# Expert tiles: finished column numbers in the tables, a tile's middle layer in one bank, first products two tiles ahead

### Which function is being tuned?

```
h = relu(xt @ W1[e] + b1[e])     # 128 -> 512 (first mixture) or 256 (second)
y = h @ W2[e] + b2[e]            # back to 128
out[t] += gate[t, e] * y
```

### What was edited?

The tables hold, for each tile, column numbers that are used as they are: the offset of the second weights and of the kept block for TensorE, the offset of the staged weights and of the block's place for VectorE. An engine loads the 16 words of 8 tiles at the head of the 8; the unpacking arithmetic is gone, and a few more VectorE instructions on one partition write the tables. A tile's hidden chunks stay in one PSUM bank of four (2 + u % 4) and in one of four SBUF places. ScalarE rectifies all chunks of even tiles, VectorE all of odd ones. First products run two tiles ahead of second products, turns three. The first mixture keeps 32 blocks where it kept 16. Some small tiles move into another buffer to make room.

```diff
         def expert_vector(dve, c, me):
...
             def rectify(u):
                 w = ring.w1[u % U]
-                for k in range(half, c.HC):
-                    last = v.tensor_scalar(ring.hid[u % 2][:, 128 * k:128 * k + 128], ps[:, 4 + u % 2, 128 * k:128 * k + 128],
+                for k in range(c.HC):
+                    last = v.tensor_scalar(ring.hid[u % 4][:, 128 * k:128 * k + 128], ps[:, 2 + u % 4, 128 * k:128 * k + 128],
                                            w[:, hid + k:hid + k + 1], 0.0, ALU.add, ALU.max)
                 last.then_inc(S(p + "hid_dve"), 1)
...
-            def tiles(first_tile, count, turns):
+            def tiles(first_tile, half, count, turns, end):
+                w1, kept = words(first_tile + 3, count)
                 for u in range(count):
                     if u < turns:
-                        dve.wait_ge(S(p + "turned"), first_tile + (u + 3))
-                        turn(u, first_tile + (u + 2))
-                    if u == 0:
-                        experts = tile_experts(dve, c, first_tile + 3, count)
-                    dve.wait_ge(S(p + "hid_filled"), first_tile + (u + 4))
-                    rectify(u + 1)
-                    stage(experts[u], u + 3)
+                        dve.wait_ge(S(p + "turned"), first_tile + (u + 4))
+                        turn(u + 3, kept[u])
+                    if u % 2 and u + 2 < end:
+                        dve.wait_ge(S(p + "hid_filled"), first_tile + (u + 3))
+                        rectify(u + 2)
+                    if u + 3 < end:
+                        if u % 2:
+                            dve.wait_ge(S(p + "hid_act"), half + (u + 1) // 2)
+                        stage(w1[u], u + 3)
...
         def expert_scalar(act, c):
...
-            def tiles(first_tile, count):
+            def tiles(first_tile, count, end):
                 for u in range(count):
-                    act.wait_ge(S(p + "hid_filled"), first_tile + (u + 4))
-                    rectify(u + 1)
-                    act.wait_ge(S(p + "res_filled"), first_tile + (u + 3))
+                    if u % 2 == 0 and u + 2 < end:
+                        act.wait_ge(S(p + "hid_filled"), first_tile + (u + 3))
+                        rectify(u + 2)
+                    act.wait_ge(S(p + "res_filled"), first_tile + (u + 1))
...
         def expert_tensor(pe, c):
...
-            def tiles(first_tile, count, turns):
+            def tiles(first_tile, half, count, turns, end):
+                w2, kept = words(first_tile, count)
                 for u in range(count):
                     if u < turns:
-                        pe.wait_ge(S(p + f"row_ld{(u + 2) % RING}"), (first_tile + (u + 2) // RING * RING) * (16 // RING) + 16)
-                        turn(u + 2)
-                        pe.wait_ge(S(p + "blocks_in"), first_tile + (u + 2))
-                    if u == 0:
-                        experts = tile_experts(pe, c, first_tile, count + 1)
-                        if turns == 0:
-                            pe.wait_ge(S(p + "blocks_in"), c.blocks)
-                    pe.wait_ge(S(p + "w1_ready"), first_tile + (u + 4))
-                    first(u + 1, first_tile + (u + 1) - experts[u + 1])
-                    pe.wait_ge(S(p + "hid_dve"), first_tile + (u + 3))
-                    pe.wait_ge(S(p + "hid_act"), first_tile + (u + 3))
-                    second(experts[u], u)
+                        pe.wait_ge(S(p + f"row_ld{(u + 3) % RING}"), (first_tile + (u + 3) // RING * RING) * (16 // RING) + 16)
+                        turn(u + 3)
+                        pe.wait_ge(S(p + "blocks_in"), first_tile + (u + 3))
+                    if u == turns:
+                        pe.wait_ge(S(p + "blocks_in"), c.blocks)
+                    if u + 2 < end:
+                        pe.wait_ge(S(p + "w1_ready"), first_tile + (u + 3))
+                        first(u + 2, kept[u])
+                    pe.wait_ge(S(p + ("hid_dve" if u % 2 else "hid_act")), half + (u // 2 + 1))
+                    pe.wait_ge(S(p + "res_ready"), first_tile + (u + 1))
+                    second(w2[u], u)
```

The words come from this function, which replaces the unpacking:

```diff
+        def pairs_of(engine, table, tau, n, top_a, top_b):
+
+            _, words = nc.values_load_multi_w_load_instructions(
+                table[0:1, bass.ds(tau * 2, 2 * n)], engines=[engine], min_val=0, max_val=max(top_a, top_b),
...
+            return [within(w, top_a) for w in words[0::2]], [within(w, top_b) for w in words[1::2]]
```

More of the change, by code:

```diff
@@ L50, in __init__ @@
         self.tiles = self.blocks + self.E - 1
-        self.full = (self.blocks - 2) // RING
+        self.full = (self.blocks - 3) // RING
         self.banks = self.E * NT // 512 or 1
@@ L64 @@
 BIGC = FFN[1].w2_at + FFN[1].E * 256
-TAB = FFN[1].tiles + 16
+TAB = FFN[1].tiles + 8
 HOLD = 128
 SPAN = 16384
-KEEP = {0: 16, 1: 67}
+KEEP = {0: 32, 1: 67}
 def ap(t, offset, dims):
@@ L186, in tower_kernel @@
         val32 = early[0:NT, 256:256 + R]
-        idsT = sb("idsT", [128, NT], I32)
-        valT = sb("valT", [R, NT])
+        idsT = cst[:, 296:296 + NT].bitcast(I32)
+        valT = cst[0:R, 264:264 + NT]
         aside = big[:, NC * GM + 160:NC * GM + 1760]
@@ L201, in tower_kernel @@
         ssm5 = early[0:NC, 384:384 + 10 * NS].rearrange("c (q r n) -> c q r n", q=5, r=2)
-        dskip = sb("dskip", [KA, NC])
+        dskip = cst[0:KA, 232:232 + NC]
         sp5 = early[:, 1024:1024 + 5 * NC].rearrange("p (q c) -> p q c", q=5)
@@ L205, in tower_kernel @@
         alpha = sb("alpha", [128, 5])
-        itI = sb("itI", [128, KA + KB], I32)
-        itF = sb("itF", [128, KA + KB])
+        itI = cst[:, 136:136 + KA + KB].bitcast(I32)
+        itF = cst[:, 184:184 + KA + KB]
         bias3, part3, rest3 = (early[0:3, 1248 + 264 * n:1248 + 264 * n + 264] for n in range(3))
@@ L215, in tower_kernel @@
         kk = big[0:KA, 9728:9728 + 2 * NC * KB].rearrange("p (c l) -> p c l", c=NC)
-        ltri = sb("ltri", [128, 2, 128], BF16)
+        ltri = sb("ltri", [128, 128], BF16)
         onesb = sb("onesb", [128, 128], BF16)
@@ L229, in tower_kernel @@
         b1r = sb("b1r", [128, 2, 128])
-        table = [sb(f"table{f}", [1, TAB], I32) for f in (0, 1)]
+        tile_table = sb("tile_table", [1, 2 * TAB], I32)
+        stage_table = sb("stage_table", [1, 2 * TAB], I32)
         place = [sb("place", [128, 4, NT], I32)] * 2
@@ L357, in take @@
                     return r
-                self.blocks = wide[:, 0:128 * KEEP[c.n]].rearrange("p (k t) -> p k t", t=128)
+                self.blocks = wide[:, 0:128 * KEEP[c.n]]
                 self.w1 = take(U, c.wcols)
                 o = max(o, 2 * NT * D)
-                self.rows, self.hid = take(RING, 128), take(2, 128 * c.HC)
+                self.rows, self.hid = take(RING, 128), take(2 if c.n else 4, 128 * c.HC)
+                if c.n:
+                    self.hid += [cst[:, 128 + 256 * n:384 + 256 * n] for n in range(2)]
                 self.res = take(RING, 128)
@@ L397, in weight_loads, with within @@
             return c.E // (8 if c.n else 4) + (W2_EARLY if c.n else 8)
[L399 to L413, removed]
+        def pairs_of(engine, table, tau, n, top_a, top_b):
+            _, words = nc.values_load_multi_w_load_instructions(
+                table[0:1, bass.ds(tau * 2, 2 * n)], engines=[engine], min_val=0, max_val=max(top_a, top_b),
+                skip_runtime_bounds_check_because="the tables hold clipped numbers of experts and places in the ring")
+            def within(word, top):
+                return nc.s_assert_within(word, 0, top, skip_runtime_bounds_check_because="the tables hold clipped numbers")
+            return [within(w, top_a) for w in words[0::2]], [within(w, top_b) for w in words[1::2]]
         def store_rows(sp, c):
@@ L449, in expert_dma @@
                 sp.wait_ge(S(p + f"res_st{u}"), 16 * (c.tiles // RING + (u < rest) + 1))
-            sp.wait_ge(S(p + "w1_ready"), c.tiles + 5)
-            sp.wait_ge(S(p + "hid_dve"), c.tiles + 3)
-            sp.wait_ge(S(p + "hid_act"), c.tiles + 3)
+            sp.wait_ge(S(p + "w1_ready"), c.tiles)
+            sp.wait_ge(S(p + "hid_dve"), c.tiles // 2)
+            sp.wait_ge(S(p + "hid_act"), c.tiles // 2)
             sp.sem_inc(S(p + "results_in"), 1)
@@ L458, in expert_vector, with stage @@
             p, ring, v = f"f{c.n}_", Ring(c), nc.vector
-            w1v = big[:, c.w1_at:c.w1_at + c.E * c.wcols].rearrange("p (e w) -> p e w", e=c.E)
-            half = c.HC // 2
+            w1v = big[:, c.w1_at:c.w1_at + c.E * c.wcols]
             hid = 128 * c.HC
[L463 to L468, removed]
+            def stage(w1, u):
+                v.tensor_copy(ring.w1[u % U], w1v[:, bass.ds(w1, c.wcols)]).then_inc(S(p + "w1_ready"), 1)
@@ L470, in rectify, with turn, words @@
+            def turn(u, kept):
+                v.tensor_copy(ring.blocks[:, bass.ds(kept, 128)], ps[:, u % 2, 0:128]).then_inc(S(p + "blocks_in"), 1)
+            def words(tau, n):
```

(135 more changed lines are left out.)

### Where does the old version spend its time?

How to read it: one execution, slowest core, us unless ns; L and a number is a source line. 1 busy time by engine, 2 the same in 40 slices (tenths; PEclk the granted TensorE clock), 3 DMA queues, 4 the chain that set the end, 5 groups by cost and what they waited for, 6 DMA issues and landing times.

```text
span 1239.3 us, 19132 instructions
## 1 busy us (share of the span) xinstructions
PE 741.1 (60%) x4620; PEld 574.2 (46%) x4621; DVE 765.7 (62%) x2153; ACT 413.3 (33%) x1123; POOL 533.4 (43%) x563
## 2 busy tenths in 40 slices
PE   0206965779999458778597313588888888541000
PEld 0105354669999324434255201376676777431000
DVE  6995275756666348888766799665665544633332
ACT  2364150624444233433103306544444444200000
POOL 7872000344441464672100005776666200377776
PEclk9657985559999656666665755599999999755555
DMA  2390049112221277566400404033333211122222
GB/s 68 112 394 1 1 146 334 71 29 66 66 68 44 54 154 144 114 143 131 76 0 1 130 0 140 18 99 86 93 85 87 71 51 51 43 61 70 62 66 62
DMA packets 107822, 108.12 MB, mean 87 GB/s; under 512 B 15875, under 2 KB 94274, under 8 KB 107522
## 3 DMA queue, kind: packets, MB, share of 16 engines
q1 hardware_dynamic: 94524, 80.48, 23.6%
q0 software_dynamic: 13248, 27.06, 8.6%
HBM read 76.08 MB, written 31.38 MB: 87 GB/s over the span
## 4 chain that ended last, share of the span: by engine, by line
PE 46%; DVE 28%; issue 8%; POOL 7%; DMA 5%; ACT 4%; DVEq 1%; SPq 1%; POOLq 0%; ACTq 0%
PE ps L551 16%; PE ps L557 11%; POOL wide L798 7%; DVE wide L1180 6%; PE ps L1746 3%; DMA wide<-results,place 3%; DVE bnst L852 3%; DVE wide L1075 2%; PE ps L1916 2%; ACT wide L1544 2%; PE ps L546 2%; PE ps L2006 2%; PE ps L1957 1%; DVE mv L855 1%; PE ps L1737 1%
## 5 line engine op out<-in xcount | busy, mean ns | idle before, releaser
L798 POOL DMA_INDIRECT wide<-results,place x192 | 185.1, 964 | 188.7 <-SPq L454 132.4
L551 PE MATMUL ps<-wide 128*128 (+1 forms) x1324 | 212.5, 293 | 47.9 <-DVE wide L467 21.0
L777 POOL DMA_INDIRECT wide<-xrows,holder x188 | 179.3, 954 | 130.2 <-PE ps L546 106.8
L551 PEld LDWEIGHTS ps<-wide 128*128 128x128 f32 x1324 | 170.9, 194 | 82.3 <-issue 73.1
L557 PE MATMUL ps<-big,wide 128*128 x1312 | 190.0, 276 | 0.0
L473 DVE TENSOR_SCALAR wide<-ps,wide 128x128 f32<-128x128 f32 x331 | 109.5, 348 | 123.7 <-PE ps L551 123.4
L518 ACT ACTIVATE wide<-ps,wide 128x128 f32<-128x128 f32 x331 | 114.1, 367 | 214.5 <-PE ps L551 214.5
L557 PEld LDWEIGHTS ps<-big,wide 128*128 128x128 f32 x1312 | 168.6, 193 | 0.0
L1180 DVE TENSOR_REDUCE wide<-ps 125x3 f32<-125x1500 f32 (+1 forms) x96 | 143.7, 1540 | 40.2 <-PE ps L1746 39.5
L1159 DVE SCALAR_TENSOR_TENSOR h<-wide,gate,h 125x128 f32<-125x128 f32 x152 | 52.7, 352 | 125.4 <-DMA wide<-results,place 123.5
L1746 PE MATMUL ps<-big 97*125 97x500 bf16 x256 | 104.9, 545 | 40.5 <-DVE wide L1180 33.6
(11 more groups left out here) (348 smaller groups left out, 1089.5 us busy)
## 6 DMA issues: line engine op xcount, KB each, us to landing
results<-wide SPq DMA_DIRECT2D x129, 128.0 KB, 1.8
big<-kappa SPq DMA_DIRECT2D x8, 1750.0 KB, 20.9
big<-parts SPq DMA_DIRECT2D x96, 125.0 KB, 5.3
big<-in_L_ffn_W_dram SPq DMA_DIRECT2D x10, 1024.0 KB, 9.4
big<-in_L_ffn_W_dram SPq DMA_DIRECT2D x64, 128.0 KB, 2.7
parts<-wide SPq DMA_DIRECT2D x24, 250.0 KB, 3.1
xrows<-wide SPq DMA_DIRECT2D x2, 1792.0 KB
wide<-results,place POOLq DMA_INDIRECT x192, 2.5
```

The source lines that it names most:

```text
L551: last = t.matmul(ps[:, (2 if k < c.HC // 2 else 4) + u % 2, 128 * k:128 * k + 128], ring.w1[u % U][:, 128 * k:128 * k + 128], turned, sta ...
L777: gp.indirect_dma_start(ring.rows[j % RING], None, xrows[:, :], bass.IndirectOffsetOnAxis(ap=holder[:, j:j + 1], axis=0)).then_inc(S(q + f ...
L798: gp.indirect_dma_start(got[n % 8], None, results[f][:, :], bass.IndirectOffsetOnAxis(ap=place[f][:, k, t:t + 1], axis=0)).then_inc(S(f"go ...
```

### What were the times without the change?

| what | before |
|---|---|
| median of 3 runs | 1241.78 us |
| profiled execution, its own time | 1241.13 us |
| span of its trace | 1239.3 us |
| TensorE busy (products) | 741.1 us, 60% |
| TensorE busy (weight loads) | 574.2 us, 46% |
| VectorE busy | 765.7 us, 62% |
| ScalarE busy | 413.3 us, 33% |
| GpSimd busy | 533.4 us, 43% |
| chain that ended last | TensorE 46%, VectorE 28%, issue 8%, GpSimd 7% |
| of it, first products (L551) and second products (L557) | 16% and 11% |

### What was predicted before the run?

Both tile stages bound the kernel, paced by VectorE's rectifying and weight copy: second mixture 267 us (4 less), first 164 (14 more), tables under 1; sum +10, so 1252 us, 8 times in 10 between 1226 and 1275.

### What happened to the run time?

Change in run time: +12.0%.

The changed kernel takes 1391.67 us (median of 10 runs, 1389.01 to 1395.9) against 1242.22 us for the kernel before (10 runs): a ratio of 1.1198, 95% interval 1.1179 to 1.1216. It is 149 us slower. The profiled execution's span is 1385.9 us, 146.6 more than before.

The account below looks back on a forecast made before the run.

Parts of the forecast that it names:

- the heads of the eights: Start of each eight tiles, second mixture: loading 16 words instead of one adds some 10 us to the pairs' 257.
- the pairs of tiles of the second mixture: Two successive tiles there: 1.7 + 1.03 = 2.73 us a pair, so 94 pairs take 257 us.
- the rest of 1.64 us: TensorE's wait for register work at the head of each eight, second mixture, kernel before; the change removes most of that arithmetic.
- The knot on VectorE: Weight copy for tile u+3 waits behind rectifying odd tile u+2: every second tile 1.7 us instead of 1.03, second mixture.
- The strongest way to the other side: VectorE's copy overlaps rectifying, heads cost nothing: second mixture drops 25 us, first stays, 1217 us; faster by over 0.3%: chance 0.27.

### Why was the prediction wrong?

Forecast: 1252 us, 10 slower; measured: 1391.67 us, 149 slower. The direction was right and one of its reasons held, but the size is far off.

- **The main cause of the outcome, and the step that failed: the heads of the eights.** At the head of each eight tiles an engine now loads 16 table words where it loaded one. The forecast's sum had 257 us for the pairs of tiles of the second mixture and put 10 us on top for all its heads, 0.4 us for each of 24; for the heads of the first mixture it put nothing. It took the rest of 1.64 us that stood there before for register work, most of which would go, and no row that it used priced a load of 16 words. On VectorE that load takes 3.8 us (35 loads, median 3.809), where one word took 0.306. VectorE starts nothing behind it meanwhile; TensorE uses up what lies ready, rests 2.8 us and in the second mixture then runs for a few us at half its clock. What the stages took beyond their pairs is the term as measured: about 108 us in the second mixture (371 less 94 pairs of 2.80) and 16 in the first (184 less 35 of 4.79). With VectorE's words replaced by the packed word and the arithmetic of before, the kernel took 1278.42 us: 113 of the 149 us gone. With the same words loaded four at a time it took 1283.17 us.
- **The clock's share.** In the second mixture the same 1627 weight loads took 235.5 us with the long loads and 189.7 us without: 46 us of TensorE's time, out of the 97 us (371 against 274) that the loads cost there. Part of the 46 is hidden behind other waits; how much, no run shows. In the first mixture the clock stays at 0.99, and the loads cost 18 us (184 against 166). The Trainium skill's page "TensorE: Matmul & The Clock Gate" (What's actually happening) describes a clock that is halved when the array has been idle and released by activity. The granted clock of the second mixture, 0.83 with the long loads and 0.99 without, agrees. The forecast had no term for it.
- **The knot on VectorE: right.** The forecast said that the copy of weights for the next first products would wait behind the rectifying of an odd tile, and that a pair would take 2.73 us in the second mixture and 4.7 in the first. The trace has 2.80 (919.69 to 922.49) and 4.79 (304.56 to 309.35). With the copy put ahead of the rectifying the kernel took 1319.3 us, 72 less than 1391.67; where VectorE already had its packed word back, that gave 63 us (1278.42 to 1215.86).
- **What it set that cost against was partly mis-sized.** For the first mixture it took 150 us as the time before, from a stretch that ran 9 us past the last tile; from first to last product it was 141, so the 166 us that the kernel with the packed word takes there are 25 more, not 14. In the second mixture that kernel takes 274 us, 6 more than before, where the forecast had 4 less.
- **The strongest way to the other side,** 1217 us if VectorE's chain were shorter and the heads cost nothing, holds for another kernel than the one forecast: with the packed word back on VectorE and the copy of weights ahead of the rectifying it takes 1215.86 us, and its second mixture falls by 25 us (268 to 243), as that way had it. In the changed kernel neither condition was met.

In the forecast's own terms: the heads came out 114 us dearer, the pairs 10 (263 and 168 us for 257 and 164), and the times before were 12 lower (268 and 141 for 271 and 150). With the 10 us that were forecast this makes the 146 us by which the two traces differ. Told by the runs, the loads on VectorE cost 113 us and the order on VectorE 63 when they are mended in this order, 103 and 72 in the other, so some 10 us belong to both; the rest of the change gains 29.

### What carries over to other kernels?

A precomputed table is not free to read: price the load of a register by its words and by its engine, and read it off the trace before trading arithmetic for words. Ask of work that a sequencer does in one piece whether it is longer than what the engines behind it have in store: here 16 words in one piece cost 113 us against the packed word, and the same words in four pieces 5. When a copy moves behind another instruction on the same engine, ask who wants it next, and when: here an exchange of two statements was worth 63 to 72 us.

### What did the runs show of the hardware?

- A register load's time goes by words, and by engine. VectorE: 1 word 0.31 us, 4 words 0.96, 8 words 2.1, 12 words 3.0, 16 words 3.8; TensorE: 1 word 0.30, 8 words 0.59, 12 words 0.85, 16 words 1.11. That is about 0.24 us a word on VectorE from 4 words on and on TensorE 0.065 for each further word from 8 on. The loads ahead of the loops do not fit these lines: VectorE's two of 6 words took only 0.82 and 1.06 us, TensorE's two of 2 words 0.55 and 0.73. Why stays open, as does why VectorE is slower than TensorE.
- While a load runs, the engine's instructions behind it are not started: 3.82 us without any VectorE work around a load of 3.6 to 3.8 us. The first of them needs a word of that load, so no run shows whether one that needs none would start. The Trainium skill's "Perfetto Trace Analysis" (Sequencer Loop) has the sequencer read the next instruction, push it into a queue if it is for the engine, and execute control instructions itself; the trace agrees.
- In the second mixture every rest of TensorE at the head of an eight was followed by a stretch at the lower clock, with weight loads at half speed (0.93 for 0.52 us): rests of 2.8 to 3.2 us in the changed kernel, of 2.3 to 2.6 with the copy of weights ahead of the rectifying. Rests of 0.8 to 0.9 us in every pair were not. In the first mixture the changed kernel's rests of 1.94 us at a head were not followed by one, nor was one of 3.09; with the copy of weights first, three of its rests of 2.5 us were, the others not (granted clock 0.95). The length of the rest alone does not tell when the clock falls; what else does stays open.
